# Centring the weights and the residual early, and normalising in two batches, in a graph layer with layer norm

**Profiler page.** One profiled execution on the slowest core, in us unless ns is written; L12 is line 12 of the kernel. 1 busy time (PEld: TensorE's weight loads), 2 busy tenths in 40 slices (PEclk: granted clock), 3 DMA queues, 4 the chain that ended last, 5 costly groups with the idle time before them and its releaser, 6 DMA issues.

```text
span 846.4 us, 3158 instructions; the slowest of 8 cores (836.1 to 846.4 us)
## 1 busy us (share of the span) xinstructions
PE 363.0 (43%) x612; PEld 156.2 (18%) x612; DVE 273.3 (32%) x200; ACT 256.2 (30%) x302; POOL 191.1 (23%) x137
## 2 busy tenths in 40 slices
PE   0205353544334343525243444334352524369875
PEld 0102121211111111112111211111110201134354
DVE  0033232333333333323233333333332323343345
ACT  0033232323333333323232333333332323253344
POOL 0992212121212121121212121212121121230001
PEclk9857658565867775667668565857667675669988
DMA  8999999999999999999999999999999999999992
GB/s 276 337 336 342 335 339 340 338 342 332 344 339 341 341 340 334 338 335 339 340 342 332 340 337 344 335 334 341 339 337 341 327 334 341 331 340 340 339 297 80
DMA packets 25940, 278.48 MB, mean 329 GB/s; under 512 B 2880, under 2 KB 3008, under 8 KB 11328
## 3 DMA queue, kind: packets, MB, share of 16 engines
q1 hardware_dynamic: 25488, 277.49, 97.2%
q10 hardware_dynamic: 432, 0.79, 0.3%
HBM read 277.22 MB, written 1.05 MB: 329 GB/s over the span
## 4 chain that ended last, share of the span: by engine, by line
DMA 87%; DVE 8%; SPq 3%; issue 1%; PE 1%; ACT 0%; POOL 0%; DVEq 0%; ACTq 0%; POOLq 0%
DMA row_ring<-rows 87%; DVE sums L330 8%; SPq L195 2%; SPq L208 1%; PE ps L436 1%; SPq L200 0%; POOL rstd L271 0%; DVEq L329 0%; ACT res L316 0%; POOL dis L239 0%; ACT tail_y L295 0%; ACT row_ring L285 0%; DVE res L383 0%; SPq L207 0%; DVE stats L352 0%
## 5 line engine op out<-in xcount | busy, mean ns | idle before, releaser
L393 PE MATMUL ps<-col_ring 128*128 128x512 f32 x424 | 305.4, 887 | 445.6 <-ACT col_ring L295 445.6
L330 DVE TENSOR_REDUCE sums<-row_ring 128x1 f32<-128x2048 f32 (+2 forms) x115 | 256.4, 2230 | 527.6 <-DMA row_ring<-rows 527.6
L285 ACT ACTIVATE row_ring<-row_ring 128x2048 f32<-128x2048 f32 (+2 forms) x115 | 214.6, 1866 | 530.5 <-DMA row_ring<-rows 530.3
L235 POOL TENSOR_TENSOR col_sum<-col_sum,col_ring 128x1024 f32<-128x1024 f32 x56 | 131.1, 2340 | 537.5 <-DMA col_ring<-far_colx 536.3
L393 PEld LDWEIGHTS ps<-col_ring 128*128 128x128 f32 x424 | 119.1, 295 | 630.9 <-issue 630.9
L239 POOL TENSOR_TENSOR dis<-deg,minus_half 128x1 f32<-128x1 f32 x56 | 30.7, 549 | 85.0 <-DVE deg L336 85.0
L393 PE MATMUL ps<-own 128*128 128x512 f32 x64 | 27.6, 592 | 0.0
L295 ACT ACTIVATE col_ring<-col_ring,dis 128x256 f32<-128x256 f32 x53 | 26.1, 493 | 4.0 <-POOL dis L239 4.0
L285 ACT ACTIVATION_READ_ACCUMULATOR row_ring<-row_ring 128x1 f32 x115 | 21.4, 186 | 0.0
L403 PE MATMUL ps<-wt_sb,xt_sb 128*128 128x256 f32 x12 | 5.4, 644 | 25.7 <-DMA xt_sb<-tail_xt 25.7
L285 ACT ACT_TABLE_LOAD x1 | 1.3, 1283 | 46.3 <-DMA row_ring<-rows 46.3
(11 more groups left out here) (29 smaller groups left out, 40.2 us busy)
## 6 DMA issues: line engine op xcount, KB each, us to landing
row_ring<-rows SPq DMA_DIRECT2D x111, 2048.0 KB, 26.4
col_ring<-far_colx SPq DMA_DIRECT2D x53, 640.0 KB, 27.9
own<-own_colx SPq DMA_DIRECT2D x2, 2560.0 KB, 16.3
col_ring<-far_colx SPq DMA_DIRECT2D x3, 512.0 KB, 27.1
row_ring<-rows SPq DMA_DIRECT2D x1, 1024.0 KB, 16.6
out<-res SPq DMA_DIRECT2D x4, 256.0 KB, 2.1
row_ring<-rows SPq DMA_DIRECT2D x1, 512.0 KB, 12.6
row_ring<-rows SPq DMA_DIRECT2D x2, 256.0 KB, 5.4
```

Source lines behind the costliest of these rows:

```text
L235: pool.tensor_tensor(col_sum[:, :], col_sum[:, :], col(j), ALU.add).then_inc(col_sum_done, 1)
L285: act.activation(part, part, ACT.Copy, accum_out=sums[:, j, 1 + 2 * c:2 + 2 * c])\
L330: dve.tensor_reduce(sums[:, j, 2 + 2 * c:3 + 2 * c], row_ring[:, n % SLOTS, width // 2:width], AX_X, ALU.add).then_inc(dve_summed, 1)
L393: ins = pe.matmul(h_ps(h, i), x[:, h * P:(h + 1) * P], columns[:, i * BANK:(i + 1) * BANK], start=first, stop=last)
```

**Old kernel.**

| what | value |
| --- | --- |
| median of 3 runs | 842.99 us |
| profiled execution, span of its slowest core (core 1) | 846.4 us |
| spans of the eight cores in it | 836.1 to 846.4 us |
| DMA busy share in the slices up to the last two | 90% or more |
| PE, DVE, ACT, POOL busy | 43%, 32%, 30%, 23% |
| first rows reach VectorE | 46.36 us |
| last rows reach ScalarE and VectorE | 832.92 us |
| ScalarE's scale of the last panel (128x256) | 0.51 us |
| VectorE's copy of 128x768 from PSUM | 0.96 us |
| four stores of 256 KB, issue to landing | 2.1 us |

**Reference program.**

```python
# x: (8192, 256), adj: (8192, 8192), W: (256, 256), b: (256,), all float32; adj is about 0.4% dense
deg = adj.sum(axis=1)
dis = (deg + 1e-8) ** (-0.5)
h = (dis[:, None] * adj * dis[None, :]) @ x
y = x + h @ W.T + b
m = jnp.mean(y, axis=-1, keepdims=True)
v = jnp.var(y, axis=-1, keepdims=True)
return (y - m) / jnp.sqrt(v + 1e-5)
```

**Patch.** The weights lose the mean of each input row over the output columns, and the residual loses its row mean, both on VectorE: the weights before the first matmul, the residual in the first two far panels. Each row of the sum in PSUM then has mean zero. The end takes the mean of squares, by ScalarE (Square with a sum) for panels 1, 4 and 6 and by VectorE's statistics for the other five. There are two batches of four panels instead of four of two; no shift is computed; ScalarE normalises panels 0, 1 and 4, VectorE panels 2 and 3 in one instruction and panels 5 to 7 in another. There are three stores: panels 0 to 3 and 5 to 7 from SyncE's queue, panel 4 from ScalarE's. The residual products of panels 4 to 7 run once the last rows have landed, just ahead of the last tail panel, and VectorE instead of ScalarE scales the last x W.

```diff
@@ -21,6 +21,7 @@
 from concourse import mybir
 from concourse.alu_op_type import AluOpType as ALU
 from contextlib import ExitStack
+import math
 
 F32 = mybir.dt.float32
 ACT = mybir.ActivationFunctionType
@@ -54,10 +55,12 @@
 MAIN = FAR - TAIL
 OWN_AT = FAR - LEAD + 1
 H_AT = MAIN
-GROUP = 2
-GROUPS = OWN // GROUP
-DVE_PANELS = (OWN - GROUP - 1, OWN - 1)
-ACT_PANELS = [t for t in range(OWN) if t not in DVE_PANELS]
+SQUARED_BY_ACT = (1, 4, 6)
+BATCH = OWN // 2
+BATCHES = OWN // BATCH
+ACT_NORMS = ((0, 1), (4,))
+DVE_NORMS = ((2, 4), (5, 8))
+LATE_RESIDUALS = 4
 
 
 def chunks_of(j):
@@ -82,7 +85,7 @@
     tail_xt = nc.dram_tensor("tail_xt", [P, TAIL, HALVES, P], F32, kind="ExternalInput").ap()
     w_t = nc.dram_tensor("w_t", [P, HALVES, D], F32, kind="ExternalInput").ap()
     bias = nc.dram_tensor("bias", [P, D], F32, kind="ExternalInput").ap()
-    out = nc.dram_tensor("out", [GROUPS, P, GROUP, D], F32, kind="ExternalOutput").ap()
+    out = nc.dram_tensor("out", [BATCHES, P, BATCH, D], F32, kind="ExternalOutput").ap()
 
     ctx = ExitStack()
     with ctx:
@@ -114,7 +117,9 @@
         mean_var = sb("mean_var", [P, OWN, 2])
         var_eps = sb("var_eps", [P, OWN])
         rstd = sb("rstd", [P, OWN])
-        shift = sb("shift", [P, OWN])
+        squares = sb("squares", [P, len(SQUARED_BY_ACT), D])
+        wt_mean = sb("wt_mean", [P, HALVES])
+        res_mean = sb("res_mean", [P, OWN])
 
 
 
@@ -159,7 +164,14 @@
         mean_var_done = sem("mean_var_done")
         var_done = sem("var_done")
         rstd_done = sem("rstd_done")
-        shift_done = sem("shift_done")
+        squared = sem("squared")
+        wt_summed = sem("wt_summed")
+        wt_mean_done = sem("wt_mean_done")
+        wt_centred = sem("wt_centred")
+        res_summed = sem("res_summed")
+        res_mean_done = sem("res_mean_done")
+        residual_centred = sem("residual_centred")
+        last_scaled = sem("last_scaled")
         act_normalised = sem("act_normalised")
         dve_normalised = sem("dve_normalised")
         out_stored = sem("out_stored")
@@ -209,13 +221,12 @@
                         .then_inc(rows_in[n % SLOTS], 16)
                 if j + LEAD < FAR:
                     load_col(j + LEAD)
-            for g in range(GROUPS):
-                by_dve = sum(t < (g + 1) * GROUP for t in DVE_PANELS)
-                sp.wait_ge(act_normalised, (g + 1) * GROUP - by_dve)
-                if by_dve > 0:
-                    sp.wait_ge(dve_normalised, by_dve)
-                sp.dma_start(out[g, :, :, :], res[:, g * GROUP:(g + 1) * GROUP, :]).then_inc(out_stored, 16)
-            sp.wait_ge(out_stored, 16 * GROUPS)
+            sp.wait_ge(act_normalised, 2)
+            sp.wait_ge(dve_normalised, 1)
+            sp.dma_start(out[0, :, :, :], res[:, 0:BATCH, :]).then_inc(out_stored, 16)
+            sp.wait_ge(dve_normalised, 2)
+            sp.dma_start(out[1, :, 1:BATCH, :], res[:, BATCH + 1:OWN, :]).then_inc(out_stored, 16)
+            sp.wait_ge(out_stored, 16 * 3)
 
 
         @block.gpsimd
@@ -261,14 +272,14 @@
                     pool.tensor_tensor(dis[:, 0:OWN], deg[:, 0:OWN], minus_half[:, :], ALU.pow)\
                         .then_inc(own_dis_done, 1)
                     pool.tensor_tensor(root[:, :], deg[:, 0:OWN], half[:, :], ALU.pow).then_inc(root_done, 1)
-                    pool.wait_ge(residual_done, 1)
+                    pool.wait_ge(residual_centred, 1)
                     pool.wait_ge(root_done, 1)
                     pool.tensor_tensor(res[:, :, :], res[:, :, :], root[:, :, None].to_broadcast([P, OWN, D]),
                                        ALU.mult).then_inc(residual_scaled, 1)
-            for g in range(GROUPS):
-                panels = slice(g * GROUP, (g + 1) * GROUP)
+            for g in range(BATCHES):
+                panels = slice(g * BATCH, (g + 1) * BATCH)
                 pool.wait_ge(var_done, g + 1)
-                pool.tensor_tensor(rstd[:, panels], var_eps[:, panels], minus_half[:, 0:GROUP], ALU.pow)\
+                pool.tensor_tensor(rstd[:, panels], var_eps[:, panels], minus_half[:, 0:BATCH], ALU.pow)\
                     .then_inc(rstd_done, 1)
 
 
@@ -310,16 +321,29 @@
                     if j == H_AT and c == CHUNKS - 1:
                         act.wait_ge(h_done, H_BANKS)
                         act.activation(h_t[:, 0, :].rearrange("p (i n) -> p i n", n=BANK), h_ps_half(0), ACT.Copy).then_inc(h_read[0], 1)
-            scale(FAR - 1)
-            for t in ACT_PANELS:
-                act.wait_ge(shift_done, t // GROUP + 1)
-                act.activation(res[:, t, :], out_ps[t], ACT.Identity, bias=shift[:, t:t + 1],
-                               scale=rstd[:, t:t + 1]).then_inc(act_normalised, 1)
+            for i, t in enumerate(SQUARED_BY_ACT):
+                act.wait_ge(out_sum_done, t + 1)
+                act.activation(squares[:, i, :], out_ps[t], ACT.Square, scale=1.0 / math.sqrt(D),
+                               accum_out=mean_var[:, t, 1:2]).then_inc(squared, 1)
+            for g, panels in enumerate(ACT_NORMS):
+                act.wait_ge(rstd_done, g + 1)
+                for t in panels:
+                    act.activation(res[:, t, :], out_ps[t], ACT.Copy, scale=rstd[:, t:t + 1])\
+                        .then_inc(act_normalised, 1)
+            act.wait_ge(act_normalised, 3)
+            act.dma_start(out[1, :, 0:1, :], res[:, BATCH:BATCH + 1, :]).then_inc(out_stored, 16)
 
 
         @block.vector
         def _(dve):
             dve.wait_ge(consts_made, CONSTS_MADE)
+            dve.wait_ge(consts_in, CONSTS_IN)
+            dve.tensor_reduce(wt_mean[:, :], wt_sb[:, :, :], AX_X, ALU.add).then_inc(wt_summed, 1)
+            dve.wait_ge(wt_summed, 1)
+            dve.tensor_scalar(wt_mean[:, :], wt_mean[:, :], 1.0 / D, None, ALU.mult).then_inc(wt_mean_done, 1)
+            dve.wait_ge(wt_mean_done, 1)
+            dve.tensor_tensor(wt_sb[:, :, :], wt_sb[:, :, :], wt_mean[:, :, None].to_broadcast([P, HALVES, D]),
+                              ALU.subtract).then_inc(wt_centred, 1)
             dve.wait_ge(xw_done, 1)
             dve.tensor_copy(tail_y[:, :, :], xw_ps).then_inc(xw_read, 1)
 
@@ -343,45 +367,54 @@
                         dve.wait_ge(h_done, H_BANKS)
                         dve.tensor_copy(h_t[:, 1, :].rearrange("p (i n) -> p i n", n=BANK), h_ps_half(1)).then_inc(h_read[1], 1)
                 degree(j)
+                if j == 0:
+                    dve.wait_ge(residual_done, 1)
+                    dve.tensor_reduce(res_mean[:, :], res[:, :, :], AX_X, ALU.add).then_inc(res_summed, 1)
+                    dve.wait_ge(res_summed, 1)
+                    dve.tensor_scalar(res_mean[:, :], res_mean[:, :], 1.0 / D, None, ALU.mult)\
+                        .then_inc(res_mean_done, 1)
+                if j == 1:
+                    dve.wait_ge(res_mean_done, 1)
+                    dve.tensor_tensor(res[:, :, :], res[:, :, :], res_mean[:, :, None].to_broadcast([P, OWN, D]),
+                                      ALU.subtract).then_inc(residual_centred, 1)
                 if j == FAR - LEAD:
                     dve.wait_ge(own_deg_summed, 1)
                     dve.tensor_scalar(deg[:, 0:OWN], deg_ps, DEG_EPS, None, ALU.add).then_inc(own_deg_done, 1)
 
+            dve.wait_ge(dis_done, FAR)
+            dve.tensor_scalar(tail_y[:, TAIL - 1, :], tail_y[:, TAIL - 1, :], dis[:, OWN + FAR - 1:OWN + FAR],
+                              None, ALU.mult).then_inc(last_scaled, 1)
+
             def statistics(t):
                 dve.wait_ge(out_sum_done, t + 1)
                 dve.bn_stats(stats[:, t, :], out_ps[t]).then_inc(stats_done, 1)
-
-            def mean_variance(t):
-                dve.wait_ge(stats_done, t + 1)
+                dve.wait_ge(stats_done, t + 1 - sum(u < t for u in SQUARED_BY_ACT))
                 dve.bn_aggr(mean_var[:, t, :], stats[:, t, :]).then_inc(mean_var_done, 1)
 
             def variance_eps(g):
-                panels = slice(g * GROUP, (g + 1) * GROUP)
-                dve.wait_ge(mean_var_done, (g + 1) * GROUP)
+                panels = slice(g * BATCH, (g + 1) * BATCH)
+                by_act = sum(t < (g + 1) * BATCH for t in SQUARED_BY_ACT)
+                dve.wait_ge(mean_var_done, (g + 1) * BATCH - by_act)
+                dve.wait_ge(squared, by_act)
                 dve.scalar_tensor_tensor(out=var_eps[:, panels], in0=deg[:, panels], scalar=NORM_EPS,
                                          in1=mean_var[:, panels, 1], op0=ALU.mult, op1=ALU.add).then_inc(var_done, 1)
 
-            def shifts(g):
-                panels = slice(g * GROUP, (g + 1) * GROUP)
+            def normalise(g):
+                first, last = DVE_NORMS[g]
+                bank = (H_BANKS + first) % BANKS
                 dve.wait_ge(rstd_done, g + 1)
-                dve.scalar_tensor_tensor(out=shift[:, panels], in0=mean_var[:, panels, 0], scalar=-1.0,
```

(45 more changed lines are left out.)

**Effect.** New time over old: 1.0034, so close to no change.

The changed kernel is slower: 846.41 us median (843.46 to 850.42, 18 runs) against 843.96 us (841.41 to 845.94, 18 runs), a ratio of 1.0034 with a 95% interval of 1.0021 to 1.0048, 1.8 to 4.1 us. The profiled execution spans 844.7 us on its slowest core, core 6; the one of before happened to be a long one (846.4 us), so the two spans are not the comparison, and what follows compares stretches of all eight cores.

A forecast was written before the change was run, and what follows sets the result against it. Row transfers were taken to bound the kernel until the last landing, then the tail. Terms summed to 0.8 us on every core, 2.5 us on a cold one; 1.8 us off 842.99 gave 841.2 us, range 839.8 to 843.0.

The forecast's parts named there:

- The step that failed: TensorE ahead of its last tail batch: eight residual matmuls fill 2.43 us of idleness, saving 1.7 us on a cold core.
- The price of the products: TensorE's tail: eight residual matmuls take half of 3.62 us, about 1.8 us.
- The longer gap ahead of the second batch: TensorE's idleness there grows from 1.28 to about 3.1 us; if the clock falls, 5.4 us and most gain lost.
- the clock of the last batch: TensorE's last tail batch, 5.38 us at a granted clock of 0.50 after idleness, should stay near 3.6 us.
- The rival that came true: Tail, slowest core: cold second batch delays the last by 1.1 us, plus a table load; 843.6 us, slower 0.08.
- The table load of ScalarE: A load for Square of about 1.3 us lands in the tail, part of the way to a slower kernel.
- A second term that missed: Behind the last matmul: chain to the last normalisation 2.85 us instead of 3.6, larger store costs 0.2; net 0.6 us saved.
- the stores: End of the kernel: the last store is 384 KB instead of 256 KB, so 0.2 us goes back.
- The scale of the last panel on VectorE: Behind the last rows: VectorE instead of ScalarE (0.51 us) gives 0.2 us.
- Centring: The two early steps fall where VectorE waits for rows; zero expected from them.

The follow-up runs named there:

- a second profile: The changed kernel as it is, run again beside the other three on the same chip: ratio 1.0040 (1.0025 to 1.0055), 846.67 us.

**Why the prediction was wrong.**

It forecast 841.2 us, 1.8 us faster; the kernel is 2.5 us slower by the medians (846.41 against 843.96 us, ratio 1.0034, 1.0021 to 1.0048).

- **The cause.** Four residual products were moved behind the landing of the last rows, ahead of the last tail batch. That move alone, made in the kernel before, gave a ratio of 1.0030 (1.0015 to 1.0046); taking it back out of the changed kernel gave 1.0009 (0.9991 to 1.0026) and, repeated, 1.0006 (0.9989 to 1.0023). So it carries nearly the whole loss. In the profile it is a last batch that starts 2.01 us behind the scale that it needs (mean of eight cores; 0.14 us before), on the slowest core 3.03 us. On two of the eight, TensorE had already fallen behind before the tail, and the 1.1 and 1.5 us there would have been the same in either order; in a second profile, where no core was behind, the mean was 2.40 us.
- **How.** Two things add up. The four late products (eight matmuls in the trace) take 1.73 us at full clock and stand in TensorE's queue between the second tail batch and the last. And the longer idle gap that they leave ahead of the second batch makes it more often, and for longer, run at a granted clock of 0.50, which is 1.2 GHz ("cold" for short): with the products late it took 5.2 to 6.6 us instead of 3.69 on all eight cores of a second profile, and over the runs 22 of 32 second batches behind a longer gap ran partly at 0.50, against nine of 32 otherwise. Either one alone nearly fits into the idle time ahead of the last batch, some 1.4 us on a core at full clock. With the products left out altogether, so that only the gap stays, six of eight second batches still took over 5 us, but the last batch was 0.48 us late and the ratio was 1.0002 (0.9983 to 1.0021). With the products late, and the second batch on time and at full clock, the last batch was 0.37 to 0.66 us late (five cores each of two kernels). Both together do not fit: an estimate from these rows is 1.73 for the products, 1.69 for a batch of 5.38 instead of 3.69, less 1.41 of idle time, and the usual 0.14, so 2.15 us; measured were 1.5 to 2.3 us on the cores whose second batch took 5.38, and up to 3.5 us where it took longer.
- **The step that failed: the eight matmuls "now fill that gap", so "a saving of 1.7 us on a core that was cold, none on one that was warm".** The price of the products (1.8 us) was right: they took 1.73 us from their first to the first matmul of the last batch at full clock. What failed is that they were taken to fit, and that the delay was put at nothing in the sum. The gap was read from one core, the slowest, where it was 2.43 us because the last rows came late. On another it was 2.63 us, but on five of the same execution 1.30 to 1.86 us, and on one 0.25 us; so on most cores the move delays the last batch where nothing is to be gained. The longer gap ahead of the second batch was seen too, from 1.28 to about 3.1 us, with the remark that most of the gain is lost if the clock falls there; no term for it entered the sum, and it cost more than the gain. Together these two gave a mean delay of 1.87 us. On the clock of the last batch the forecast came out in number: two of eight cores ran it partly at half clock before (5.38 and 5.09 us), none in two profiles of the changed kernel, worth 0.27 us a core in the first. That the late products did this is not shown: with all residual products early none of 16 last batches ran at half clock either, where the idle time ahead of them was at most 1.66 us.
- **The rival that came true.** The longer gap, the cold second batch and the delayed last batch were named as the way to a slower kernel, at 843.6 us and with 0.08 for slower. The mechanism was right. Its delay (1.1 us) was too small: it was 1.87 us on average, 3.03 us on the slowest core, where the second batch took 5.77 us, and a half-clock batch took up to 6.6 and not 5.4 us elsewhere. The 843.6 us come out of 842.99 only if 1.1 us of delay and 1.3 us of a table load are set against the full forecast gain of 1.8 us, most of which this rival denies, so they were too low for that reason too. Its chance was far too low. It was treated as something for the slowest core alone, though nearly every core gets the gap: in the second profile all eight had one of over 3 us. The table load of ScalarE that was added to it did not come: the page after lists one load, as before, and Square took 0.38 us.
- **A second term that missed: 0.6 us saved behind the last matmul.** No shift, statistics shared with ScalarE and wider, fewer operations were to save it. It was 0.03 us saved up to the last normalisation (3.49 to 3.46) and 0.35 us lost in the stores (2.60 to 2.95), where 0.2 us had been allowed. On the slowest core the three links from the last matmul to the end of the last normalisation took 1.15, 1.16 and 1.05 us with their waits, 3.36 us together, where 2.85 had been forecast (from terms that add up to 2.80). The power of four panels took 1.01 us where that of two took 0.70 us and 0.71 had been put in; on the slowest core statistics, aggregate and variance took 1.06 us from the start of the last statistics (838.48) to 839.54, where 0.95 had been put in; the multiply over three panels took 0.96 us as forecast. From the last matmul to the end 0.32 us is lost instead of 0.6 us gained.
- **What held.** The scale of the last panel on VectorE saved 0.20 us (2.18 to 1.98 us from the last rows to the end of the scale). Centring cost nothing that can be measured: with all of the change but the late products the intervals of both ratios hold 1. VectorE's two large centring steps lie between its chunk sums, while it would have waited for rows:

```profile
54.67 2.29 DVE L372 TENSOR_REDUCE res_mean<-res 128x8 f32<-128x2048 f32 x1
...
70.71 3.04 DVE L378 TENSOR_TENSOR res<-res,res_mean 128x2048 f32<-128x2048 f32 x1
75.69 1.91 ACT L296 ACTIVATE row_ring<-row_ring 128x2048 f32<-128x2048 f32 x1 [5.25 <-DMA row_ring<-rows]
75.70 2.29 DVE L354 TENSOR_REDUCE sums<-row_ring 128x1 f32<-128x2048 f32 x1 [1.95 <-DMA row_ring<-rows]
```

These are VectorE's mean and subtraction of the residual, and the start of the next chunk on either engine. The idle times of the two engines ahead of that chunk end with the landing of the rows, on VectorE as on ScalarE.

What stays open: how much of the kernel's loss would remain if the second batch never ran at half clock, and why it does on one core and not on another. Eight matmuls by zeros in the gap were to show it, but on two cores, at a granted clock of 0.81, they made the first batch end 1.3 and 1.5 us after the scale that the second waits for, and the ratio was 1.0024 (1.0011 to 1.0038).

**What to carry to other kernels.**

Hold work that is to be moved into an idle gap ahead of the last product against that gap on every core, not on the slowest one alone, since the core that is slowest changes from run to run. Ask too what the place that it leaves will do to TensorE's clock, and put a number for it into the sum. Work that the last product does not need is safer ahead of it, in time that ends with a wait anyway. A short chain of small operations was not shortened here by fewer, wider batches: the power grew from 0.70 to 1.01 us, the last store from 256 to 384 KB, and 0.32 us was lost.

**What the hardware did that was not expected.**

- **An idle gap does not decide the clock by its length.** Two cores of the kernel before ran the same 14 us of work back to back at full clock (products of W, residual products, first batch) ahead of their gaps. The shorter gap was followed by a batch that fell to half clock, the longer one was not (core 2, then core 3):

```profile
821.19 5.38 PE L436 MATMUL ps<-tail_y,col_ring 128*128 128x256 f32 x16 [2.40 <-ACT tail_y L295]
...
821.18 3.69 PE L436 MATMUL ps<-tail_y,col_ring 128*128 128x256 f32 x16 [2.72 <-ACT tail_y L295]
```

  In the late move made alone, gaps of 2.67 to 3.58 us were followed by a full-clock batch (3.69 us) on five cores, while one of 2.73 us was followed by a batch that took 6.71 us. The Trainium skill, "TensorE: Matmul & The Clock Gate", Part 1, says that the gate's timing is not tied to the start of the kernel and so varies from run to run. Full and half clock behind gaps of one length fit that; the traces do not show that it is the reason.
- **A third level, 0.81, at times on two cores of a die.** In some executions TensorE had a granted clock of 0.81 in the tail, and a batch of 16 took 4.37 us instead of 3.62. With the gap filled it stood on cores 6 and 7 and not on 4 and 5 of the same die, in the same stretch of the span (core 5, then core 7):

```profile
820.00:822.00 2.00, 2.00 (x11) 1.75 (x10) 1.27 (x2) 0.82 (x2) 0.48 (x1) 1.00 0.06 25
...
820.00:822.00 2.00, 2.00 (x9) 1.68 (x9) 1.21 (x2) 0.76 (x2) 0.54 (x1) 0.81 0.19 74
```

  In one execution of the changed kernel with all residual products early it was cores 4 and 5 that had 0.81 in these two microseconds, and 6 and 7 had 1.00. The same page of the Trainium skill, Part 1, describes this level, 13/16 of full speed (1.95 GHz), as a peak-current limit that takes the whole die once a third core on it runs dense matmuls. The level agrees. The extent agrees in the profiled execution of the changed kernel, where all four cores of die 1 showed 0.81 in part of the tail. It does not in the two executions above, where it held for two of the four cores of die 1, by times that each core counts from its own first instruction; there the measurement decides.
- **The power on GpSimd grows with its width.** 128x1 took 0.55 us, 128x2 0.70 us, 128x4 1.01 us and 128x8 1.65 us, about 0.16 us for each further column.
